# Node stage of a graph network layer: the second FFN product gives rows instead of columns

### Which function is being tuned?

```python
out = out @ Wo_w + Wo_b
h = _layernorm(h_n + out, ln1_g, ln1_b)
ff = jax.nn.gelu(h @ ffn1_w + ffn1_b, approximate=False) @ ffn2_w + ffn2_b
h = _layernorm(h + ff, ln2_g, ln2_b)
...
x = _layernorm(x + h, axis=-1)
```

### What does the change do?

`turn_back` is gone. In `down` a tile of a_hi or a_lo (128 nodes) is now the stationary operand and 256 columns of W2 are moving, so that the sums come out in rows, in two sets of PSUM banks. GpSimd makes the residual side in rows from n1 (nh = n1 * g1 + (be1 + b2)), VectorE adds the two in rows. The products' input is n1 without g1 and be1: W1 is scaled by g1, and be1 @ W1 is added to b1, once, in the sort stage. ScalarE takes h_hi straight from the PSUM of the transposes, and VectorE, not GpSimd, makes h_lo. The second statistics move from step 4 to step 2, and h_lo is made at step 5.

```diff
@@ sort_stage, ScalarE / TensorE / VectorE
+                    for k in range(KD):
+                        a = act.activation(wts[n][0][:, k, :], stage[n][:, k, :], ACT.Copy, scale=g1_c[:, k:k + 1])
...
+            for f in range(NF):
+                for k in range(KD):
+                    mm = pe.matmul(p_b1[:, f:f + 1], stage["1"][:, k, f * P:(f + 1) * P], be1_c[:, k:k + 1],
+                                   start=(k == 0), stop=(k == KD - 1))
...
+            dve.tensor_tensor(b1_c[:], b1_c[:], p_b1[:], ALU.add).then_inc(s_b1, 1)
@@ node_stage, GpSimd
-                    n = J * lanes(g0 + 1)
-                    for k in range(KD):
-
-                        pool.wait_ge(n_hhi, 2 * g + 3 + k)
-                        pool.tensor_tensor(h_lo[:, 1 - u, k, 0:n], h32[:, 1 - u, k, 0:n],
-                                           h_hi[:, 1 - u, k, 0:n].bitcast(F32), ALU.subtract).then_inc(n_hlo, 1)
+                    q = lanes(g0 + 1)
+                    pool.wait_ge(n_c2, 1)
+                    pool.wait_ge(n_n1, g + 2)
+                    if g0 >= 1:
+
+                        pool.wait_ge(n_t, 2 * g)
+                    pool.tensor_tensor(nh[0:q, 1 - u, :, :], n1[0:q, 1 - u, :, :],
+                                       g1_r[0:q, :].unsqueeze(1).to_broadcast([q, J, D]), ALU.mult).then_inc(n_g1, 1)
+                    pool.wait_ge(n_g1, g + 2)
+                    pool.tensor_tensor(nh[0:q, 1 - u, :, :], nh[0:q, 1 - u, :, :],
+                                       b2_r[0:q, :].unsqueeze(1).to_broadcast([q, J, D]), ALU.add).then_inc(n_nh, 1)
@@ TensorE, down
-                for m in range(KD):
-                    if f == 0 and g0 >= 1:
-
-                        pe.wait_ge(n_t, 2 * g - 1 + m)
-                    pe.matmul(p_f[m][:, 0:n], w2_hi[:, f, m * P:(m + 1) * P], a_hi[:, s, 0:n],
-                              start=(f == 0), stop=False)
-                    pe.matmul(p_f[m][:, 0:n], w2_lo[:, f, m * P:(m + 1) * P], a_hi[:, s, 0:n],
-                              start=False, stop=False)
+                if f == 0 and g0 >= 2:
+
+                    pe.wait_ge(n_t, 2 * g - 2)
+                for j in range(J):
+                    acc = p_f[u][j // 2][0:q, j % 2, :]
+                    tile = a_hi[:, s, j * q:(j + 1) * q]
+                    pe.matmul(acc, tile, w2_hi[:, f, :], start=(f == 0 and j % 2 == 0), stop=False,
+                              skip_group_check=True)
+                    pe.matmul(acc, tile, w2_lo[:, f, :], start=False, stop=False, skip_group_check=True)
                 pe.wait_ge(n_alo, NF * g + f + 1)
-                for m in range(KD):
-                    mm = pe.matmul(p_f[m][:, 0:n], w2_hi[:, f, m * P:(m + 1) * P], a_lo[:, s, 0:n],
-                                   start=False, stop=(f == NF - 1))
+                for j in range(J):
+                    mm = pe.matmul(p_f[u][j // 2][0:q, j % 2, :], a_lo[:, s, j * q:(j + 1) * q], w2_hi[:, f, :],
+                                   start=False, stop=(f == NF - 1), skip_group_check=True)
                 mm.then_inc(n_f, 1)
-            def turn_back(g, g0):
...
@@ ScalarE
-                            act.activation(h_hi[:, 1 - u, k, 0:n], h32[:, 1 - u, k, 0:n],
-                                           ACT.Copy).then_inc(n_hhi, 1)
+                            act.activation(h_hi[:, 1 - u, k, 0:n], p_n[k][:, 0:n], ACT.Copy).then_inc(n_hhi, 1)
@@ VectorE
-                for m in range(KD):
-                    dve.scalar_tensor_tensor(out=t_sb[:, m, 0:n], in0=p_f[m][:, 0:n], scalar=b2_c[:, m:m + 1],
-                                             in1=h32[:, u, m, 0:n], op0=ALU.add, op1=ALU.add).then_inc(n_t, 1)
+                for i in range(2):
+                    dve.tensor_tensor(t_sb[0:q, u, 2 * i:2 * i + 2, :], p_f[u][i][0:q, :, :],
+                                      nh[0:q, u, 2 * i:2 * i + 2, :], ALU.add).then_inc(n_t, 1)
...
-                    op = dve.bn_stats(st[0:q, J + j, :], p_b[j // 2][0:q, j % 2, :])
+                    op = dve.bn_stats(st[0:q, J + j, :], t_sb[0:q, u, j, :])
...
-                    dve.tensor_scalar(h32[:, u, k, 0:n], p_n[k][:, 0:n], g1_c[:, k:k + 1], be1_c[:, k:k + 1],
-                                      ALU.mult, ALU.add).then_inc(n_h32, 1)
+                    dve.tensor_tensor(h_lo[:, u, k, 0:n], p_n[k][:, 0:n], h_hi[:, u, k, 0:n].bitcast(F32),
+                                      ALU.subtract).then_inc(n_hlo, 1)
...
-                    if f == 3 and live(g0 + 1):
-                        first_out(g + 1, g0 + 1)
-                    if f == 4 and live(g0 - 1):
+                    if f == 5 and live(g0 + 1):
+                        first_low(g + 1, g0 + 1)
+                    if f == 2 and live(g0 - 1):
                         second_statistics(g - 1, g0 - 1)
```

More of the change, by code:

```diff
@@ L89, in build @@
         b1_c = sb("b1_c", [P, NF])
-        b2_c = sb("b2_c", [P, KD])
         g1_c = sb("g1_c", [P, KD])
@@ L98, in build, with sort_stage @@
         sort_stage(nc, src, dst, wq, wkv, wo, w1, w2,
-                   ((bq_c, bq), (bkv_c, bkv), (b1_c, b1), (b2_c, b2), (g1_c, ln1_g), (be1_c, ln1_b)),
+                   ((bq_c, bq), (bkv_c, bkv), (b1_c, b1), (g1_c, ln1_g), (be1_c, ln1_b)),
                    ((bo_r, bo), (g2_r, ln2_g), (be2_r, ln2_b)),
+                   b1_c, g1_c, be1_c,
                    wts, ident, head_sum, ones, edge_idx, rows_by_low, rows_sorted, penalty_row, place_of_node)
         edge_stage(nc, x, edge_attr, wts, ident, head_sum, bq_c, bkv_c, bo_r, edge_idx, penalty_row, attn_rows)
-        node_stage(nc, x, wts, ident, b1_c, b2_c, g1_c, be1_c, bo_r, g2_r, be2_r, place_of_node, attn_rows, out)
-def sort_stage(nc, src, dst, wq, wkv, wo, w1, w2, columns, broadcasts, wts, ident, head_sum, ones, edge_idx,
+        node_stage(nc, x, wts, ident, b1_c, ln1_g, ln1_b, b2, bo_r, g2_r, be2_r, place_of_node, attn_rows, out)
+def sort_stage(nc, src, dst, wq, wkv, wo, w1, w2, columns, broadcasts, b1_c, g1_c, be1_c, wts, ident, head_sum, ones, edge_idx,
                rows_by_low, rows_sorted, penalty_row, place_of_node):
@@ L152, in sort_stage @@
         p_before = pb("p_before", [P, 2])
+        p_b1 = pb("p_b1", [P, NF])
         s_in = sem("s_in")
@@ L183, in sort_stage @@
         s_put = sem("s_put")
+        s_b1 = sem("s_b1")
         w_dram = {"q": wq, "kv": wkv, "o": wo, "1": w1, "2": w2}
@@ L269, in _ @@
                 act.wait_ge(s_w[n], 16)
-                act.activation(wts[n][0][:], stage[n][:], ACT.Copy).then_inc(s_whi, 1)
+                if n == "1":
+                    act.wait_ge(s_small, 16 * (len(columns) + len(broadcasts)))
+                    for k in range(KD):
+                        a = act.activation(wts[n][0][:, k, :], stage[n][:, k, :], ACT.Copy, scale=g1_c[:, k:k + 1])
+                    a.then_inc(s_whi, 1)
+                else:
+                    act.activation(wts[n][0][:], stage[n][:], ACT.Copy).then_inc(s_whi, 1)
             def stage_step(i, h, u, first):
@@ L322, in _ @@
             pe.matmul(p_before[:, 1:2], ones[:], totals[:, 0:1], start=False, stop=True).then_inc(s_bef, 1)
+            pe.wait_ge(s_w["1"], 16)
+            pe.wait_ge(s_small, 16 * (len(columns) + len(broadcasts)))
+            for f in range(NF):
+                for k in range(KD):
+                    mm = pe.matmul(p_b1[:, f:f + 1], stage["1"][:, k, f * P:(f + 1) * P], be1_c[:, k:k + 1],
+                                   start=(k == 0), stop=(k == KD - 1))
+            mm.then_inc(s_b1, 1)
         @block.vector
@@ L435, in _ @@
                 dve.wait_ge(s_whi, n + 1)
-                dve.tensor_tensor(wts[w][1][:], stage[w][:], wts[w][0][:].bitcast(F32), ALU.subtract).then_inc(s_wlo, 1)
+                if w == "1":
+                    for k in range(KD):
+                        op = dve.scalar_tensor_tensor(out=wts[w][1][:, k, :], in0=stage[w][:, k, :],
+                                                      scalar=g1_c[:, k:k + 1], in1=wts[w][0][:, k, :].bitcast(F32),
+                                                      op0=ALU.mult, op1=ALU.subtract)
+                    op.then_inc(s_wlo, 1)
+                else:
+                    dve.tensor_tensor(wts[w][1][:], stage[w][:], wts[w][0][:].bitcast(F32),
+                                      ALU.subtract).then_inc(s_wlo, 1)
+            dve.wait_ge(s_b1, 1)
+            dve.tensor_tensor(b1_c[:], b1_c[:], p_b1[:], ALU.add).then_inc(s_b1, 1)
             dve.wait_ge(s_final, 48)
@@ L873, in _, with node_stage @@
             over_groups(dve, group)
-def node_stage(nc, x, wts, ident, b1_c, b2_c, g1_c, be1_c, bo_r, g2_r, be2_r, place_of_node, attn_rows, out):
+def node_stage(nc, x, wts, ident, b1_c, ln1_g, ln1_b, b2, bo_r, g2_r, be2_r, place_of_node, attn_rows, out):
     with ExitStack() as ctx:
@@ L885, in sem @@
             return ctx.enter_context(nc.semaphore(name))
+        g1_r = sb("g1_r", [P, D])
+        be1_r = sb("be1_r", [P, D])
+        b2_r = sb("b2_r", [P, D])
```

(83 more changed lines are left out.)

### Where does the old version spend its time?

How to read it: one execution, slowest core, us unless ns; L and a number is a source line. 1 busy time by engine, 2 the same in 40 slices (tenths; PEclk the granted TensorE clock), 3 DMA queues, 4 the chain that set the end, 5 groups by cost and what they waited for, 6 DMA issues and landing times. The chain is left out here.

```text
span 3674.2 us, 54844 instructions
## 1 busy us (share of the span) xinstructions
PE 3126.4 (85%) x14682; PEld 2515.0 (68%) x14682; DVE 2999.9 (82%) x7226; ACT 1848.0 (50%) x3093; POOL 1963.1 (53%) x1429
## 2 busy tenths in 40 slices
PE   2050488888888499999999999999999999999997
PEld 2040366666666388888888888888888888888886
DVE  8386288888888478888888888888888888888887
ACT  1000122222222166666666666666666666666665
POOL 4727556666664355555555555555555555555552
PEclk7575699999999699999999999999999999999998
DMA  1000322222222101111111111111111111111111
GB/s 49 3 1 1 67 69 78 76 75 73 75 75 53 33 29 51 51 42 49 50 51 51 40 51 50 51 42 48 50 50 51 39 51 50 51 42 48 50 50 38
DMA packets 118317, 179.29 MB, mean 49 GB/s; under 512 B 56290, under 2 KB 76972, under 8 KB 118266
## 3 DMA queue, kind: packets, MB, share of 16 engines
q1 hardware_dynamic: 78650, 127.49, 11.7%
q0 software_dynamic: 39616, 51.20, 5.4%
HBM read 153.37 MB, written 64.93 MB: 59 GB/s over the span
## 5 line engine op out<-in xcount | busy, mean ns | idle before, releaser
L1192 DVE TENSOR_TENSOR a_lo<-a,a_hi 128x512 fp32r<-128x512 f32 (+1 forms) x784 | 758.0, 967 | 285.8 <-ACT a_hi L1150 281.9
L1144 ACT ACTIVATE a<-p_a,b_c 128x512 f32<-128x512 f32 (+1 forms) x784 | 538.7, 687 | 679.7 <-PE p_a L1061 618.7
L1015 POOL DMA_INDIRECT z<-attn_rows,slot x392 | 471.5, 1203 | 458.7 <-ACT z L1133 350.6
L1074 PE MATMUL p_f<-a_hi,w_hi 128*128 128x512 f32 x1568 | 633.7, 404 | 0.2 <-DVE t_sb L1203 0.2
L1056 PE MATMUL p_a<-h_hi,w_hi 128*128 128x512 f32 x1568 | 630.5, 402 | 1.6 <-ACT h_hi L1179 1.6
L1057 PE MATMUL p_a<-h_hi,w_lo 128*128 128x512 f32 x1568 | 621.1, 396 | 0.0
L1076 PE MATMUL p_f<-a_hi,w_lo 128*128 128x512 f32 x1568 | 620.8, 396 | 0.0
L1150 ACT ACTIVATE a_hi<-a 128x512 fp32r<-128x512 f32 (+1 forms) x784 | 494.5, 631 | 71.8 <-ACT a L1144 0.4
L1061 PE MATMUL p_a<-h_lo,w_hi 128*128 128x512 f32 x1568 | 493.5, 396 | 0.0
L1080 PE MATMUL p_f<-a_lo,w_hi 128*128 128x512 f32 x1568 | 492.7, 395 | 0.0
L1025 POOL TENSOR_TENSOR x<-xt,be_r 128x1024 f32<-128x1024 f32 x98 | 234.9, 2397 | 454.6 <-DVE r L1307 454.5
(11 more groups left out here) (150 smaller groups left out, 5934.8 us busy)
## 6 DMA issues: line engine op xcount, KB each, us to landing
xt<-in_x_dram SPq DMA_DIRECT2D x97, 512.0 KB, 4.0
out_dram<-o SPq DMA_DIRECT2D x97, 512.0 KB, 4.8
attn_rows<-y SPq DMA_DIRECT2D x25, 512.0 KB, 3.1
pen<-penalty_row SPq DMA_DIRECT2D x25, 256.0 KB, 4.2
z<-attn_rows,slot POOLq DMA_INDIRECT x392, 2.6
got<-in_x_dram,idx POOLq DMA_INDIRECT x200, 2.8
st<-in_L_gnn_ffn_w_dram SPq DMA_DIRECT2D x2, 1024.0 KB, 10.3
rows_by_low<-rows_st,rank_st POOLq DMA_INDIRECT x100, 2.2
```

The lines of the kernel that those rows point to most:

```text
L1015: pool.indirect_dma_start(z[0:q, u, j, :], None, attn_rows, bass.IndirectOffsetOnAxis(ap=slot[0:q, u, j:j + 1], axis=0), bounds_check=E_PA ...
L1074: pe.matmul(p_f[m][:, 0:n], w2_hi[:, f, m * P:(m + 1) * P], a_hi[:, s, 0:n], start=(f == 0), stop=False)
L1144: act.activation(a32[:, s, 0:n], p_a[f % 2][:, 0:n], ACT.Gelu, bias=b1_c[:, f:f + 1]).then_inc(n_a32, 1)
L1192: dve.tensor_tensor(a_lo[:, s, 0:n], a32[:, s, 0:n], a_hi[:, s, 0:n].bitcast(F32), ALU.subtract).then_inc(n_alo, 1)
```

### What were the times without the change?

| | before |
|---|---|
| time, median of 3 runs | 3672.38 us (3670.91 to 3672.84) |
| profiled execution, span | 3674.2 us |
| TensorE, VectorE, ScalarE, GpSimd busy, whole span | 85%, 82%, 50%, 53% |
| 2100 to 2800 us (node stage): TensorE busy | 700.00 us, granted clock 1.00 |
| the same: VectorE, ScalarE, GpSimd busy | 603.10, 471.35, 376.85 us |
| one 128x512 matmul of the first product, mean | 396 ns |
| VectorE's waits for ScalarE's a_hi, 1500 to 3500 us | 222.4 us |

### What happened to the run time?

New time over old: 1.033, so slower.

| | before | after |
|---|---|---|
| time, median | 3672.36 us (3670.91 to 3672.84) | 3793.26 us (3792.35 to 3794.05) |
| profiled execution, span | 3674.2 us | 3792.0 us |
| a_lo subtractions in 1500 to 3500 us | 658 | 627 |
| one group of 512 nodes (2000 us / (number / 8)) | 24.32 us | 25.52 us |

The ratio is 1.033, with a 95% interval of 1.0315 to 1.0345: the change makes the kernel slower by 121 us. The loss is 1.20 us per group, and 98 groups make 118 us of it.

The account below looks back on a forecast made before the run. TensorE was taken to bound the node stage. Savings of 0.79 and 0.08 us less 0.19 gave 0.68 us per group, 67 us over 98 groups: 3605 us, plus about 5 for GpSimd: 3610 us, range 3593 to 3655 (8 in 10).

Parts of the forecast that it names:

- TensorE bounds the kernel before: Node stage: TensorE busy for all 700.00 us between 2100 and 2800 us, at a granted clock of 1.00.
- its transposes of the second product back to rows: TensorE, between two passes' products: removing eight transposes saves 0.79 us, and about 0.08 more for the slow restart.
- The second product as 96 matmuls of 256 columns: TensorE, second product: 11.42 us against 11.23 as 48 matmuls of 512 columns, plus 0.19 us.
- A TensorE group loses 0.68 us: TensorE, per group of 512 nodes: about 0.68 us less, 67 us over 98 groups, which gives 3605 us.
- GpSimd's new passes are worth about 5 us in all: GpSimd beside VectorE's low halves (mean 976 ns): more contention and small stalls, about 5 us in all, an estimate.
- VectorE keeps its count of operations: VectorE: the copy with g1 and be1 becomes h's low half; residual and statistics stay, so the count is unchanged.
- The way to the other side: GpSimd-VectorE loop through z, statistics and n1: contention stretches a group to 25.2 us, kernel about 3750 us; slower, chance 0.08.

### Why was the prediction wrong?

The main cause of the loss is the two passes that the change gives GpSimd (nh = n1 * g1, then + (be1 + b2), 128x1024 each). They hold back VectorE's subtraction a_lo = a - a_hi, which makes the low half of the second product's input, runs eight times per group and has both its inputs in SBUF. With the two passes left out the kernel takes 3593.9 us, 199 us below the 3793.3 us of the change and 78 us below the 3672.4 us of before. With five GpSimd memsets in their place, 4.6 us of work that only writes but for an addition of one column, it takes 3600.1 us, and with six, 5.5 us against the passes' 5.2 us, 3634.5 us. How much the passes cost depends on VectorE's order. The change moved the second statistics to step 2 and put h_lo, the low half of the first product's input, at step 5, so three a_lo follow one another while GpSimd's passes follow one another, and the three take 8.38 us where a free one takes 0.68. With the statistics alone moved back to step 4 the change takes 3672.9 us; with h_lo alone moved to step 4 it takes 3692.2 us.

The Trainium skill, in "SBUF — State Buffer", section "Who interferes with whom", says that a VectorE instruction with two SBUF inputs contends with a GpSimd instruction that reads SBUF but not with one that only writes. The traces agree: in the kernel before, an a_lo that starts beside a GpSimd addition ends 0.55 us after it, and two a_lo beside memsets take 1.29 us in all.

Step by step:

- TensorE bounds the kernel before, and its transposes of the second product back to rows cost it about 0.87 us per group: this fits. Without the two passes TensorE is again busy 700.00 of 700 us, and a group is shorter by about that much.
- The second product as 96 matmuls of 256 columns costs 0.19 us more than as 48 of 512: right in kind, a little large. Without the two passes one of the eight steps of a group that has no transposes takes 2.824 us where it took 2.812 before (means over 1900 to 2300 us), 0.10 us per group.
- A TensorE group loses 0.68 us: too small, and the change could have given more. Without the two passes a group is 2000 / (683 / 8) = 23.43 us against 24.32, so 0.89 us. About 0.16 us of the difference stood in the trace of before and was left out of the sum: the waits of the second product's weight loads for t_sb, the sum of product and residual, 13.2 us in 2000 us. That these waits went with the change is read from the trace, not tested alone.
- GpSimd's new passes are worth about 5 us in all, through more contention and small stalls. This is the step that failed. They are worth 199 us: 159 us of it goes when six memsets make GpSimd's work as long without reading, and the other 41 us only when that work goes too. I had set the passes against the mean a_lo of 976 ns as if contention were a small slowdown. The trace of before already held what happens: an a_lo of 1.67 us that ends 0.55 us after a GpSimd pass, and a_lo of 0.68 us where no pass was under way. A mean over both kinds hid it. The mean a_lo became 1493 ns, 4.1 us more per group, while VectorE had 24.32 x (1 - 603.10 / 700) = 3.4 us idle per group to absorb it.
- "VectorE keeps its count of operations": true, and it says nothing of their order. Order decides whether VectorE has other work during a pass. It was worth 120 us.
- The way to the other side was a loop: GpSimd's passes up to z, then the statistics, the norm chain and n1, the normed rows that TensorE's transposes to columns need. Stretched by contention it would make a group 25.2 us and the kernel 3750 us, at a chance of 0.08. This was the path on which the time was lost: TensorE now waits 1.7 us per group for n1, where it did not wait before, and a group takes 25.52 us. What it had wrong is where the stretch arises. VectorE never waits for z itself in the changed kernel; it is held at three a_lo, one pass each. With six memsets, which make GpSimd's chain as long as in the changed kernel, the time is 3634.5 us, so the length alone accounts for 34 us over the shorter chain, not for 121.

What stays open: no version that keeps the passes and also lets TensorE run without waits was tried. So it is not shown how much of the 78 us can be kept with the right result, since the kernels without the passes and with memsets leave the residual out. Why a held a_lo ends 0.55 us after the pass, when a free one takes 0.68 us, is not shown either.

### What carries over to other kernels?

Before work is given to GpSimd, list VectorE's instructions with both inputs in SBUF that will run beside it, and look at their single durations instead of the mean: the spread between 0.68 and 1.67 us here was waiting that the profile shows as busy. Put work with one SBUF input, or with an input in PSUM, between such instructions, so that VectorE does not wait through a whole pass: here the statistics (1.39 us) or the two subtractions that make h_lo (1.27 us) ran inside passes without being held. Cutting the passes up shortens each wait but lengthens GpSimd's chain; look first whether something waits at its end. With the two passes cut into four each, the mean a_lo fell to 862 ns, but the chain grew from 10.4 to 12.1 us and the kernel still took 3760.2 us.

### What did the runs show that was not expected?

- The two engines take turns. In the changed kernel a pass of GpSimd that comes while an a_lo has its turn is held in its place: the second nh pass takes 2727 ns on average against 2410 for the first, and the pass over z 2853 ns against 2404 with the two passes left out. So three a_lo in a row wait for three passes, not one.
- A memset of 128x1024 on GpSimd takes 0.96 us and does not hold VectorE's subtractions with two SBUF inputs: two of them beside four memsets take 1.29 us together.
- Moving one block of 1.39 us in VectorE's program, with no instruction added or removed, changed the kernel by 120 us, 3.2%.
- A GpSimd pass of 128x256 takes 834 to 965 ns on average in the sliced kernel, and one with no a_lo beside it 723 ns, where a quarter of the whole pass would be 0.60 us.
